# A sequence adapter with weights chosen by role: what one indirect load brings is laid out contiguously in HBM

**Profile.** How to read it: one execution, slowest core, us unless ns; L and a number is a source line. 1 busy time by engine, 2 the same in 40 slices (tenths; PEclk the granted TensorE clock), 3 DMA queues, 4 the chain that set the end, 5 groups by cost and what they waited for, 6 DMA issues and landing times.

```text
span 138.7 us, 1624 instructions; the slowest of 8 cores (131.9 to 138.7 us)
## 1 busy us (share of the span) xinstructions
PE 99.7 (72%) x434; PEld 45.2 (33%) x434; DVE 88.8 (64%) x192; ACT 68.1 (49%) x95; POOL 46.5 (34%) x54
## 2 busy tenths in 40 slices
PE   0000395997897998992798999499999999996000
PEld 0000131443333353431343545244444544442000
DVE  0540693148987944069984789656999599359830
ACT  4000632399969966358199995295036132140000
POOL 4057797720077078500000100311011728201730
PEclk9999999999999999999999999999999999999955
DMA  0008899999999999999897100030003330610303
GB/s 4 27 0 236 185 267 344 366 340 314 305 172 180 389 261 320 411 311 162 234 339 267 57 0 0 2 149 5 0 0 151 151 152 6 260 45 0 146 5 151
DMA packets 5355, 23.29 MB, mean 168 GB/s; under 512 B 857, under 2 KB 857, under 8 KB 4194
## 3 DMA queue, kind: packets, MB, share of 16 engines
q0 software_dynamic: 5040, 23.07, 53.3%
q1 hardware_dynamic: 306, 0.11, 0.4%
HBM read 18.98 MB, written 4.19 MB: 167 GB/s over the span
## 4 chain that ended last, share of the span: by engine, by line
PE 33%; DVE 24%; DMA 11%; ACT 11%; issue 9%; another core or an unknown queue 4%; POOL 3%; DVEq 1%; POOLq 1%; SPq 0%; ACTq 0%
PE u_ps L944 19%; PE z_ps L932 10%; DVE weights L650 10%; DMA stage<-w_down,half_at 8%; ACT weights L391 5%; DMA const<-consts 3%; ACT weights L395 2%; DVE hT L701 2%; DVE rows L745 2%; DVE rows L737 2%; PE u_ps L951 2%; POOL stage L281 1%; PE hT_ps L896 1%; ACT x L408 1%
## 5 line engine op out<-in xcount | busy, mean ns | idle before, releaser
L944 PE MATMUL u_ps<-weights,hT 128*128 (+1 forms) x192 | 43.9, 379 | 1.1 <-DVE weights L650 1.1
L932 PE MATMUL z_ps<-weights,x 128*128 (+1 forms) x144 | 32.6, 379 | 3.7 <-DVE x L670 2.6
L915 PE MATMUL z_ps<-stage,xT 128*128 128x512 f32 x32 | 16.4, 655 | 18.0 <-DMA xT<-x,half_row_at 16.3
L944 PEld LDWEIGHTS u_ps<-weights,hT 128*128 128x128 f16 x192 | 18.4, 98 | 22.4 <-issue 1.1
L932 PEld LDWEIGHTS z_ps<-weights,x 128*128 128x128 f16 x144 | 13.9, 98 | 20.1 <-issue 5.4
L307 POOL DMA_INDIRECT out<-rows,row_at x8 | 9.1, 1138 | 31.6 <-DVE rows L745 31.4
L303 POOL TENSOR_TENSOR norm<-norm,minus_half 128x1 f32<-128x1 f32 x8 | 6.4, 804 | 30.0 <-ACT norm L437 29.6
L391 ACT ACTIVATE weights<-stage 128x1024 bf16<-128x1024 f32 (+1 forms) x6 | 8.0, 1333 | 16.5 <-DMA stage<-w_down,quarter_at 14.0
L434 ACT ACTIVATE spread<-rows,moments 128x1024 bf16<-128x1024 f32 x7 | 8.0, 1143 | 15.4 <-DVE moments L713 15.4
L915 PEld LDWEIGHTS z_ps<-stage,xT 128*128 128x128 f32 x32 | 6.2, 207 | 25.6 <-issue 22.1
L745 DVE SCALAR_TENSOR_TENSOR rows<-rows,norm,gamma_beta_at 128x1024 f32<-128x1024 f32 x8 | 10.3, 1284 | 3.1 <-POOL norm L303 2.1
(11 more groups left out here) (101 smaller groups left out, 110.6 us busy)
## 6 DMA issues: line engine op xcount, KB each, us to landing
rows<-x,half_row_at POOLq DMA_INDIRECT x8, 22.3
out<-rows,row_at POOLq DMA_INDIRECT x8, 3.4
xT<-x,half_row_at POOLq DMA_INDIRECT x6, 18.6
rows<-biases SPq DMA_DIRECT2D x1, 54.0 KB
const<-consts SPq DMA_DIRECT2D x1, 47.5 KB, 3.6
stage<-w_down,quarter_at POOLq DMA_INDIRECT x2
weights<-w_up,half_at POOLq DMA_INDIRECT x2, 15.0
weights<-w_down,half_at POOLq DMA_INDIRECT x2, 16.2
```

What stands on the lines that cost most here:

```text
L915: pe.matmul(z_ps[:, s % 2, :], transposed(s)[:, c * P:(c + 1) * P], staged(0, c * K, K), start=(c == 0), stop=False)
L932: pe.matmul(z_ps[:, s % 2, :], x16[:, s % 2, a, c * P:(c + 1) * P], w_at(rank[s], DOWN, w, c * K, K), start=(c == 0 and a == HI and w == H ...
L944: pe.matmul(u_ps[:, s % 2, n * BANK:(n + 1) * BANK], hT[:, s % HTRING, a, c, :], w_at(rank[s], UP, w, c * H + n * BANK, BANK), start=(c == ...
```

**Timings so far.**

- time, median of 3 runs: 140.3 us (139.47 to 140.66)
- the profiled execution: its time, and its span on the slowest core: 140.52 us, 138.7 us
- spans of cores 0 to 7: 132.8, 131.9, 133.6, 133.4, 132.4, 138.5, 132.6, 138.7 us
- busy: TensorE, VectorE, ScalarE, GpSimd: 72%, 64%, 49%, 34%
- indirect DMA queue: 5040 packets, 23.07 MB, 53.3% of 16 engines' span
- HBM read, written: 18.98 MB, 4.19 MB

**Computes.**

```python
# x (64, 128, 1024) f32; role (64,) in 1..2; R = 3 roles, H = 1024, K = 512, f32
h = einsum('bsh,bhk->bsk', x, W_down[role]) + b_down[role][:, None, :]
h = gelu(h, approximate=False)
u = einsum('bsk,bkh->bsh', h, W_up[role]) + b_up[role][:, None, :]
y = x + u
yn = (y - mean(y)) * rsqrt(var(y) + 1e-5)          # over the last axis
out = yn * gamma[role][:, None, :] + beta[role][:, None, :]
```

**Change tried.** The arrays in HBM get another order, and the row numbers of the loads change with them; what lands in SBUF, in which order and in pieces of which size, stays. Before, partition p's row of a sequence was 8 KB, x transposed and x side by side, and a load of one took 4 KB out of every 8. A quarter of W_down was 4 KB out of every 16, a half of W_down or W_up 8 KB out of every 16. Now each of these loads reads 128 rows that follow each other: 512 KB or 1 MB in one run. W_down is kept twice for this, by quarters (the first two, the only ones that are loaded as quarters) and by halves. VectorE computes three small tables of row numbers for the weights where there were two, and GpSimd waits for the last two of them together.

```diff
--- before.py
+++ after.py
@@ -67,8 +67,10 @@
 BIAS_ROWS = R * PARTS
 
 
-ROLES, SEQ, TIE, PARTITION, QUARTERS, PIECE_HALVES, HALVES = 0, 2 * R * N, 2 * R * N + N, 2 * R * N + 2 * N, \
-    2 * R * N + 2 * N + 1, 2 * R * N + 2 * N + 5, 2 * R * N + 2 * N + 7
+ROLES, SEQ, TIE, PARTITION, QUARTERS, DOWN_HALVES, UP_HALVES, HALVES = 0, 2 * R * N, 2 * R * N + N, \
+    2 * R * N + 2 * N, 2 * R * N + 2 * N + 1, 2 * R * N + 2 * N + 3, 2 * R * N + 2 * N + 5, 2 * R * N + 2 * N + 7
+
+QUARTER_ROWS, DOWN_ROWS, UP_ROWS, X_ROWS = 8 * P, 4 * P, 2 * P, 2 * P
 LESS_FIRST = HALVES + 2 * N
 LESS_SECOND, FIRST_ROW, ROLE_ROWS = LESS_FIRST + 1, LESS_FIRST + 2, LESS_FIRST + 2 + R
 CONSTS = ROLE_ROWS + R
@@ -84,9 +86,10 @@
     c[:, TIE:PARTITION] = -1.0
     c[:, TIE:TIE + R] = N * np.arange(R)
     c[:, PARTITION] = p
-    c[:, QUARTERS:PIECE_HALVES] = 4 * p[:, None] + np.arange(4)
-    c[:, PIECE_HALVES:HALVES] = 2 * p[:, None] + np.arange(2)
-    c[:, HALVES:LESS_FIRST] = np.tile(2 * p[:, None] + np.arange(2), (1, N))
+    c[:, QUARTERS:DOWN_HALVES] = p[:, None] + P * np.arange(2)
+    c[:, DOWN_HALVES:UP_HALVES] = p[:, None] + P * np.arange(2) + 2 * P
+    c[:, UP_HALVES:HALVES] = p[:, None] + P * np.arange(2)
+    c[:, HALVES:LESS_FIRST] = np.tile(p[:, None] + P * np.arange(2), (1, N))
 
     c[:, LESS_FIRST] = -(p % PARTS >= 1).astype(np.float32)
     c[:, LESS_SECOND] = -(p % PARTS >= 2).astype(np.float32)
@@ -96,13 +99,13 @@
 
 
 def adapter(nc, x, role, consts, w_down, w_up, biases, gamma_beta, out):
-    H = x.shape[1] // 2
+    H = x.shape[1]
     K = biases.shape[1] - H
     HC, KC = H // P, K // P
     WSIZE = H * K // P
     BANK = 512
     XRING, HTRING = 6, 3
-    assert x.shape[0] == N * P and K == BANK and H == 2 * BANK and biases.shape == (BIAS_ROWS, K + H)
+    assert x.shape[0] == N * X_ROWS and K == BANK and H == 2 * BANK and biases.shape == (BIAS_ROWS, K + H)
 
     with ExitStack() as ctx:
         def sb(name, shape, dt):
@@ -142,8 +145,9 @@
         role_keys = sb("role_keys", [P, 2, 8], F32)
         top_role = sb("top_role", [P, R], I32)
         role_by_rank = sb("role_by_rank", [P, R], I32)
-        quarter_at = sb("quarter_at", [P, R, 4], I32)
-        half_at = sb("half_at", [P, R, 2], I32)
+        quarter_at = sb("quarter_at", [P, R, 2], I32)
+        down_half_at = sb("down_half_at", [P, R, 2], I32)
+        up_half_at = sb("up_half_at", [P, R, 2], I32)
         keyed = sb("keyed", [P, 2, R, N], F32)
         keys = sb("keys", [P, 3, N], F32)
         later = sb("later", [P, N], F32)
@@ -275,8 +279,13 @@
             def load_w(m, load):
                 q, count = W_LOADS[m][load]
                 parts = PIECES[m] // count
-                src = (w_down, w_up)[m % 2].rearrange("r (q n) -> (r q) n", q=parts)
-                at = (quarter_at if parts == 4 else half_at)[:, m // 2, q // count:q // count + 1]
+                if parts == 4:
+                    src, table = w_down, quarter_at
+                elif m % 2 == DOWN:
+                    src, table = w_down.rearrange("(r q) n -> r (q n)", q=2), down_half_at
+                else:
+                    src, table = w_up, up_half_at
+                at = table[:, m // 2, q // count:q // count + 1]
                 size = WSIZE // parts
                 pool.indirect_dma_start(staged(m, q // count * size, size), None, src, bass.IndirectOffsetOnAxis(at, 0)
                                         ).then_inc(w_loaded[m][q], DMA)
@@ -284,7 +293,7 @@
             def load_half(s, half):
 
                 at = half_row_at[:, s, half:half + 1]
-                pool.indirect_dma_start(transposed(s) if half == X_T else row(s), None, x.rearrange("r (q n) -> (r q) n", q=2),
+                pool.indirect_dma_start(transposed(s) if half == X_T else row(s), None, x,
                                         bass.IndirectOffsetOnAxis(at, 0)
                                         ).then_inc((xT_loaded, x_loaded)[half][s], DMA)
 
@@ -322,7 +331,7 @@
             pool.wait_ge(rows_indexed, 1)
             load_half(0, X_T)
             load_w(0, 1)
-            pool.wait_ge(halves_indexed, 1)
+            pool.wait_ge(halves_indexed, 2)
             load_w(0, 2)
             load_half(1, X_T)
             load_half(2, X_T)
@@ -553,12 +562,13 @@
                                        ALU.logical_shift_right, ALU.bitwise_and))
                 link(dve.tensor_tensor(keys[:, 1, :], keys[:, 0, :], const[:, SEQ:TIE], ALU.add))
 
-                for at, pieces, first, ready in ((quarter_at, 4, QUARTERS, weights_indexed),
-                                                 (half_at, 2, PIECE_HALVES, halves_indexed)):
+                for at, of_role, first, ready in ((quarter_at, QUARTER_ROWS, QUARTERS, weights_indexed),
+                                                  (down_half_at, DOWN_ROWS, DOWN_HALVES, halves_indexed),
+                                                  (up_half_at, UP_ROWS, UP_HALVES, halves_indexed)):
                     dve.scalar_tensor_tensor(
-                        out=at[:, :, :], in0=role_by_rank[:, :].unsqueeze(2).broadcast_to([P, R, pieces]),
-                        scalar=float(P * pieces),
-                        in1=const[:, first:first + pieces].unsqueeze(1).broadcast_to([P, R, pieces]),
+                        out=at[:, :, :], in0=role_by_rank[:, :].unsqueeze(2).broadcast_to([P, R, 2]),
+                        scalar=float(of_role),
+                        in1=const[:, first:first + 2].unsqueeze(1).broadcast_to([P, R, 2]),
                         op0=ALU.mult, op1=ALU.add).then_inc(ready, 1)
 
             def sort_sequences():
@@ -566,7 +576,7 @@
                 link(dve.tensor_copy(top_seq[:, :], keys[:, 2, :]))
                 link(dve.tensor_scalar(seq_at[:, :], top_seq[:, :], N - 1, None, ALU.bitwise_and))
                 dve.scalar_tensor_tensor(out=half_row_at[:, :, :],
-                                         in0=seq_at[:, :].unsqueeze(2).broadcast_to([P, N, 2]), scalar=float(2 * P),
+                                         in0=seq_at[:, :].unsqueeze(2).broadcast_to([P, N, 2]), scalar=float(X_ROWS),
                                          in1=const[:, HALVES:LESS_FIRST].rearrange("p (n q) -> p n q", q=2),
                                          op0=ALU.mult, op1=ALU.add).then_inc(rows_indexed, 1)
                 step(dve.tensor_scalar(row_at[:, :], seq_at[:, :], float(P), const[:, PARTITION:PARTITION + 1],
@@ -1022,15 +1032,19 @@
 
     x = np.asarray(x).reshape(CORES, N, P, H)
     xT = x.reshape(CORES, N, P, HC, P).transpose(0, 1, 4, 3, 2).reshape(CORES, N, P, H)
-    both = np.ascontiguousarray(np.stack([xT, x], 3)).reshape(CORES, N * P, 2 * H)
+    both = np.ascontiguousarray(np.stack([xT, x], 2)).reshape(CORES, N * X_ROWS, H)
     role = np.ascontiguousarray(np.asarray(itok_B_1_2).reshape(CORES, N))
+
+
+    by_partition = np.asarray(L0_cond_W_down).reshape(R, HC, P, K).transpose(0, 2, 1, 3).reshape(R, P, HC * K)
+    quarters = by_partition.reshape(R, P, 4, 2 * K).transpose(0, 2, 1, 3).reshape(R, QUARTER_ROWS // 2, 2 * K)
+    half_rows = by_partition.reshape(R, P, 2, 4 * K).transpose(0, 2, 1, 3).reshape(R, QUARTER_ROWS // 2, 2 * K)
 
     shared = {
         "consts": constants(),
-        "w_down": np.ascontiguousarray(np.asarray(L0_cond_W_down).reshape(R, HC, P, K).transpose(0, 2, 1, 3)
-                                       ).reshape(R * P, HC * K),
-        "w_up": np.ascontiguousarray(np.asarray(L0_cond_W_up).reshape(R, KC, P, H).transpose(0, 2, 1, 3)
-                                     ).reshape(R * P, KC * H),
+        "w_down": np.concatenate([quarters, half_rows], 1).reshape(R * QUARTER_ROWS, 2 * K),
+        "w_up": np.ascontiguousarray(np.asarray(L0_cond_W_up).reshape(R, 2, KC // 2, P, H).transpose(0, 1, 3, 2, 4)
+                                     ).reshape(R * UP_ROWS, KC // 2 * H),
         "biases": np.repeat(np.concatenate([np.asarray(L0_cond_b_down), np.asarray(L0_cond_b_up)], 1), PARTS, 0),
         "gamma_beta": np.concatenate([np.asarray(L0_cond_gamma), np.asarray(L0_cond_beta)], 1),
     }
```

**Effect.** Faster: a run takes 1.2% less time than it did.

The changed kernel took 138.76 us (median of 5, 137.96 to 139.02), the kernel before 140.5 us in the same rounds. The ratio is 0.988, with a 95% interval of 0.984 to 0.993: faster by 1.2%.

What follows compares the result with a forecast made beforehand. Transfer engines were taken as nearly full until about 75 us, but only the start as counting on the chain. 140.3 us less 1.5 for the start and 1.0 for the wait gave 137.8 us, range 134.3 to 141.2.

Steps and rivals of the forecast that it cites:

- The start counts and the rest of the loading doesn't: Little transfer time lies on the chain; from about 76 us TensorE is fed from what has landed, so the start counts.
- Pieces or holes: Loads until about 75 us: piece size or holes may set the rate; only the holes' cost can be won, possibly nothing.
- The term for the start: Chain's wait for the half of W_down, ending at 23.35 us: faster arrival saves 1.5 us, all reaching the end.
- The term for the wait at 55 us: VectorE's 5.25 us wait for TensorE's sum: quicker loads shorten or move it by 0 to 4.6 us, counted 1.0.
- The feared slower outcome: Neighbouring pieces meet in one memory part; loads in the first 23 us take 1.7 us more; 142 us; slower 0.12.

**Why the prediction was mostly right, and where it missed.**

**What made the kernel faster.** The first four loads (two quarters and a half of the first W_down, and x transposed of sequence 0, 2.6 MB in all) arrive sooner from contiguous runs. So VectorE reads the first weight sum, the sum of squares from which the scale of the first weights is made, at 25.2 us instead of 26.2 (mean of the cores), and everything behind it follows as before. With only these four loads from runs, the kernel took 0.991 of the time before (0.987 to 0.994), against 0.988 (0.984 to 0.993) for the whole change. With all loads but these from runs, it took 1.006 (1.002 to 1.011). So the gain lies in these four loads.

**The start counts and the rest of the loading doesn't: right.** The prediction held that from about 76 us TensorE is fed from what has landed, and that only the start puts transfer time on the chain. On cores without the long wait that is told of below it is even stronger: after 27 us no transfer rate showed in the time. From the first sum to the end they took 106.5 to 106.7 us in both kernels, though from 38 to 45 us the rate rose from 238 to 350 GB/s on average.

**Pieces or holes: left open, now measured.** It had said that the rows cannot tell whether small pieces or the holes between them slow the transfers, and that the change can win only what the holes cost. With x alone in runs, in pieces of 4 KB as before, the stretch of the x loads ran at 337 GB/s; with the weights alone in runs it stayed at 249. So for x, 4 KB of every 8, it was the holes. For the weights' halves, 8 KB of every 16, no cost of the holes was seen once the start was over: the stretch from 28 to 38 us, at 322 GB/s before and 336 after, ran at 319 with the weights alone in runs and at 337 with x alone.

The Trainium skill, "DMA: Bandwidth & Descriptors", section "Latency and other measured facts", reports copies between HBM tensors whose per-partition row pitch was a large power of two: 207 GB/s at 512 KiB and 103 at 4 and 8 MiB. It infers, without calling it verified, that lock-stepped streams meet in the same memory channels, and advises padding or contiguous tiles. The drop seen here is in that direction at a pitch of only 8 KB (238 against 350 GB/s, means); no run here shows the mechanism.

**The term for the start: mechanism right, size too large.** The prediction took 1.5 us, from a wait for the half of W_down that ended at 23.35 us on the slowest core, at a rate halfway between two measured ones, 267 and 362 GB/s. On that core the half did come 1.63 us earlier, at 21.72 us, and yet nothing was gained: the first sum stayed at 27.3 to 27.4 us. That the size fits there is in part luck, since the core moved 209 GB/s from 8 to 23.35 us, 3.2 MB with the loads behind the four, and not 267. Over the cores ScalarE began on that half at 21.8 us on average before and 20.5 us after, a gain of 1.2 us. Only 0.9 us of it reached the first sum in the profiles. The term that missed is this one: it followed one load on one core and let all of it reach the end. Beside it runs a second path, the first x transposed and the 16 float32 matmuls that take 9.2 us in a row (15.18 to 24.40 us on core 3 after the change). The first matmul started at 15.9 us on average before and 15.2 after. Before, the half of W_down was on the chain of six cores and this path on that of two; after, it is three and five. On a second chip the four cores without long waits took 131.8 us on average over four executions of the changed kernel, against 133.1 over seven of the one before: 1.2 us less.

**The term for the wait at 55 us: wrong.** The prediction saw that on the two slowest cores VectorE waits 5 us for a sum over x; on one of them TensorE's record dates that sum at 54.87 us. It supposed something queued behind the loads, and counted 1.0 us for quicker loads. The quicker loads gave nothing: the wait was 5.25 and 5.30 us before, and 5.26 to 5.30 us in two profiles of the changed kernel. Nor is it a matter of two cores only: their two neighbours on the same die waited 1.7 and 3.0 us, 2.3 and 3.0 after the change, which does not show in the slowest core's time. It had also allowed that the wait may move. In the first pair of profiles it was on cores 5 and 7 before and 1 and 3 after, which looks like an effect of the change and isn't. On one chip cores 5 and 7 were the longest two in all 18 executions of the kernel before, and on another cores 1 and 3 in both kernels. Its guess about the origin holds in part: with the last seven loads of x and one of gamma and beta issued only from 59 us on, no core waited and the kernel took 134.5 us. So the wait comes with loads that are issued or under way, but not in proportion to their speed.

**The sum.** 2.5 us were forecast and 1.7 measured (140.5 to 138.8): 0.3 to 0.6 less for the start, the whole of 1.0 less for the wait, and 0.5 to 0.8 more because the slowest core gained more than the average one. The changed kernel's long-waiting cores happened to be early ones (first sum at 24.45 and 24.68 us, against 27.09 and 27.36 before). In part that is luck: their first load was issued at 7.63 us against 8.06, before any layout can count, while the mean of all cores did not move (7.8 us). The feared slower outcome, transfer engines that ask for neighbouring pieces at once and meet in one part of the memory, did not show: no stretch of the first 24 us got slower on average.

**What to carry to other kernels.**

A load path can go from ragged to level and finish 6 us earlier for nothing. Find the last instruction that waited for a load, compare from there to the end in both traces, and count only what moved ahead of it; and look at all cores, since the load on the chain of one need not be that of the next. When the slowest core differs from the others by one wait, that wait is a separate problem with its own price: here about 4 us (138.8 to 134.5 us), more than twice what the layout was worth.

**What the runs showed of the hardware.**

- In a stretch of mostly 4 KB rows fetched at a pitch of 8 KB, each core moved 238 GB/s on average (173 to 299), and 350 (335 to 364) when the rows lay one behind the other, at a DMA share near 1 in both. With only x laid out so it was 337, with only the weights 249. The spread between the cores shrank with it.
- The first eight float32 matmuls, with which TensorE's work begins, took 5.1 to 6.5 us on the sixteen cores of the two profiles, the next eight, of the same shape, 3.7. On core 3 after the change TensorE's weight loads start 0.85 us apart up to 18.72 us and 0.43 us apart from 19.40 us on, with no wait for data between them and with a granted clock of 1.00 throughout. What makes the first ones slow isn't shown. They lie on the chain, and their scatter is as large as the gain of the change.
- TensorE's record and what its reader sees can lie 5 us apart. On core 3 after the change the tiny matmul is recorded at 52.26 us for 0.18 us, and VectorE goes on at 57.47, while later matmuls are recorded in between. The Trainium skill, "Perfetto Trace Analysis", section "Tensor Engine Instruction (MATMUL, LD_WEIGHTS)", says that a matmul's reported end is computed and not observed. The trace here agrees that such a row is no proof that the result had been delivered. The waits of this length were all on one die of a chip, and this die's traces also lack some 50 to 145 of about 1,215 semaphore updates. With the late loads held back updates are missing as well and there is no wait, so the gaps in the records alone do not make it; whether the wait depends on the recording stays open.
- On core 3 of the changed kernel the granted clock fell to its lower level, 1.2 GHz, for 3.4 us from 63.6 us on, after TensorE had been idle for 2.65 us up to 62.46; core 1 did the same half a microsecond earlier. From the first sum to the end core 3 took 111.46 us and core 1 111.36, against 111.35 us on core 7 before, whose clock stayed at 2.4 GHz after an idle time of 2.64 us up to 65.04: the lower clock cost nothing that can be seen.
